# A two-layer decoder on one core: three score banks and one helper bank, with parts of the projections on POOL

### Which function is being tuned?

```python
x = x + L0_attn(layernorm(x))          # 16 heads of 8, rotary
x = x + L0_xattn(ctx, ctx, layernorm(x), mask)   # 16 heads of 8
x = x + L0_ffn(layernorm(x))           # expert choice, 8 experts + shared, 128 -> 512 -> 128
x = x + L1_attn(layernorm(x))          # 16 query heads, one k and v
x = x + L1_xattn(layernorm(x), ctx)    # 8 heads of 64
x = x + L1_ffn(layernorm(x))           # top 2 of 8 experts + shared (residual on the normalised x)

def _layernorm(x, axis=-1, eps=1e-05):
    m = jnp.mean(x, axis=axis, keepdims=True)
    v = jnp.var(x, axis=axis, keepdims=True)
    return (x - m) / jnp.sqrt(v + eps)

# rotary, layer 0
q_rot = jnp.concatenate([-q2, q1], axis=-1)
return (q * cos + q_rot * sin, k * cos + k_rot * sin)
```

### What was edited?

The score ring grows from 2 to 3 banks and the helper ring shrinks from 2 to 1. The normalisation's last step (`ln2`) goes from DVE to POOL. In self-attention 0 a projection and its product with the permuted weights (for the rotary sum) were one step with two helper banks; they are now two steps, `perm` and `proj`, with one bank each. DVE still multiplies by the cosine and the sine, POOL takes the sum, and for all projections POOL makes the f16 rounding (`ch`) that ACT made.

```diff
-NST, NMX, NMI, NPT, NQS = 2, 3, 2, 8, 3
+NST, NMX, NMI, NPT, NQS = 3, 3, 1, 8, 3
...
     def self_project(ph, b):
         rope = ph == SELF0
-        return [(("proj", ph, b, "q"), 1 + rope), (("proj", ph, b, "k"), 1 + rope), (("v", ph, b), 1)]
+        halves = [[(("perm", ph, b, which), 1)] if rope else [] for which in "qk"]
+        return halves[0] + [(("proj", ph, b, "q"), 1)] + halves[1] + [(("proj", ph, b, "k"), 1), (("v", ph, b), 1)]
...
+                if kind == "ln2":
+                    ph, b = args
+                    k = nth[key]
+                    pool.wait_ge(sem("rstd_ready"), k + 1)
+                    if k >= 2:
+                        helper_filled(pool, helper_of[("xT",) + norms[k - 2]])
+                    for t in range(QT):
+                        last = eng.tensor_scalar(xn[:, k % 2, t, :], x[:, b * QT + t, :], mv[:, t, 0:1], rstd[:, t:t + 1],
+                                                 ALU.subtract, ALU.mult)
+                    last.then_inc(sem("xn_ready"), 1)
...
+                    if ph == SELF0:
+                        pool.wait_ge(sem("rope_ready"), 2 * done(kind, *args))
+                        if nth[key]:
+                            pool.wait_ge(sem("cl_ready"), nth[key])
+                        eng.tensor_tensor(cf[:], rope[:, 0], rope[:, 1], ALU.add).then_inc(sem("cf_ready"), 1)
+                    pool.wait_ge(sem("cf_ready"), done(kind, *args))
+                    eng.tensor_copy(ch[:, qk, 0:m], cf[:, 0:m]).then_inc(sem("ch_ready"), 1)
...
-                    if ph == SELF0:
-                        act.wait_ge(sem("cf_ready"), done(*key))
-                    else:
+                    if ph != SELF0:
...
-                    copy(ch[:, qk, 0:m], cf[:, 0:m]).then_inc(sem("ch_ready"), 1)
+                        act.sem_inc(sem("cf_ready"), 1)
...
-                        names = [name, name[:2] + "p0"] if ph == SELF0 else [name]
-                        for k, nm in enumerate(names):
-                            helper_free(hb + k)
-                            three(mi[:, (hb + k) % NMI, :], w(nm), w(nm, 1), xh[:, b], xl[:, b])\
-                                .then_inc(sem("helper_filled"), 1)
+                        helper_free(hb)
+                        three(o, w(name), w(name, 1), xh[:, b], xl[:, b]).then_inc(sem("helper_filled"), 1)
+                elif kind == "perm":
+                    ph, b, which = args
+                    once("pack_low", needs_pack[ph])
+                    helper_read(pe, helper_of[("xT", ph, b)])
+                    name = f"w{which}p0"
+                    helper_free(hb)
+                    three(o, w(name), w(name, 1), xh[:, b], xl[:, b]).then_inc(sem("helper_filled"), 1)
...
-                elif kind == "ln2":
-                    ph, b = args
-                    k = nth[key]
-                    dve.wait_ge(sem("rstd_ready"), k + 1)
-                    if k >= 2:
-
-                        helper_filled(dve, helper_of[("xT",) + norms[k - 2]])
-                    for t in range(QT):
-                        last = eng.tensor_scalar(xn[:, k % 2, t, :], x[:, b * QT + t, :], mv[:, t, 0:1], rstd[:, t:t + 1],
-                                                 ALU.subtract, ALU.mult)
-                    last.then_inc(sem("xn_ready"), 1)
...
+                elif kind == "perm":
+                    helper_filled(dve, hb)
+                    dve.wait_ge(sem("const_loaded"), 16)
+                    if nth[key]:
+                        dve.wait_ge(sem("cf_ready"), nth[key])
+                    eng.tensor_tensor(rope[:, 1], o, cst("sin"), ALU.mult).then_inc(read_sem(hb), 1)
                 elif kind == "proj" and args[0] == SELF0:
                     ph, b, which = args
-                    helper_filled(dve, hb + 1)
+                    helper_filled(dve, hb)
...
-                    eng.tensor_tensor(rope[:, 1], mi[:, (hb + 1) % NMI, :], cst("sin"), ALU.mult).then_inc(read_sem(hb + 1), 1)
+                    helper_read(dve, helper_of["perm", ph, b, which])
                     helper_read(dve, hb)
-                    helper_read(dve, hb + 1)
-                    if nth[key]:
-                        dve.wait_ge(sem("cl_ready"), nth[key])
-                    eng.tensor_tensor(cf[:], rope[:, 0], rope[:, 1], ALU.add).then_inc(sem("cf_ready"), 1)
+                    dve.sem_inc(sem("rope_ready"), 2)
```

### What does the profiler show before the change?

One profiled execution on the slowest core, in us unless ns is written; L12 is line 12 of the kernel. 1 busy time (PEld: TensorE's weight loads), 2 busy tenths in 40 slices (PEclk: granted clock), 3 DMA queues, 4 the chain that ended last, 5 costly groups with the idle time before them and its releaser, 6 DMA issues.

```text
span 1285.0 us, 25343 instructions
## 1 busy us (share of the span) xinstructions
PE 1100.6 (86%) x8859; PEld 577.5 (45%) x8859; DVE 979.7 (76%) x2154; ACT 850.2 (66%) x1503; POOL 327.2 (25%) x304
## 2 busy tenths in 40 slices
PE   5897888888999777799977988898789988799998
PEld 1222222224554455566743222222157765566666
DVE  4889797943443687999979688878466546899998
ACT  2675666775666666688853677777644446688886
POOL 3103010030000553466532000000000004465553
PEclk8887898988999799999988799999999998899999
DMA  3100000000000000000000000000000000010001
GB/s 127 65 1 1 1 20 1 1 2 1 2 1 1 19 20 20 20 28 30 21 1 19 2 1 1 1 1 2 1 1 1 2 9 19 20 30 20 28 12 35
DMA packets 13795, 18.83 MB, mean 15 GB/s; under 512 B 1563, under 2 KB 8219, under 8 KB 13544
## 3 DMA queue, kind: packets, MB, share of 16 engines
q1 hardware_dynamic: 13672, 17.20, 4.3%
HBM read 16.15 MB, written 1.05 MB: 13 GB/s over the span
## 4 chain that ended last, share of the span: by engine, by line
PE 42%; DVE 26%; issue 9%; ACT 7%; POOL 1%; DVEq 0%; ACTq 0%; POOLq 0%
DVE x L1439 9%; PE pv L1043 7%; DVE cross L597 4%; PE st L1019 4%; PE mx L993 4%; ACT pt L836 2%; DVE on L597 2%; PE mi L1050 2%; PE mx L920 2%; DVE xn L1238 1%; PE mx L922 1%; PE mx L921 1%; PE st L920 1%; PE st L922 1%; PE st L921 1%
## 5 line engine op out<-in xcount | busy, mean ns | idle before, releaser
L836 ACT ACTIVATE pt<-st 128x512 f32<-128x512 f32 (+1 forms) x608 | 337.7, 596 | 158.2 <-PE st L1019 92.5
L1275 DVE TENSOR_REDUCE mneg<-mx 128x1 f16<-128x512 f32 x512 | 324.4, 686 | 54.3 <-PE mx L993 52.9
L877 ACT ACTIVATE pt<-st,b 128x512 f32<-128x512 f32 x288 | 198.0, 688 | 101.3 <-PE st L922 89.2
L1019 PE MATMUL st<-qs,ks 32*128 32x512 f16 x512 | 162.4, 404 | 48.2 <-ACT pt L836 36.2
L686 POOL TENSOR_TENSOR rstd<-veps,minus_half 128x4 f32<-128x4 f32 x24 | 24.2, 1010 | 552.7 <-DVE veps L1229 552.6
L920 PE MATMUL mx<-w2h,cross 128*128 128x128 f16 x768 | 143.1, 223 | 24.7 <-DVE x L1447 23.9
L597 POOL TENSOR_TENSOR cross<-pt,cross 128x512 f16<-128x512 f32 x102 | 125.1, 1233 | 153.5 <-ACT cross L756 150.3
L993 PE MATMUL mx<-ks,qs 32*128 32x512 f16 x512 | 149.8, 410 | 9.2 <-DVE mneg L1275 7.4
L1043 PE MATMUL pv<-pt,va 128*32 128x512 f32 x1024 | 154.0, 677 | 2.3 <-ACT pt L836 2.3
L1439 DVE SCALAR_TENSOR_TENSOR x<-b,gate,x 128x128 f32<-128x128 f32 x240 | 153.3, 639 | 0.7 <-DVE x L1423 0.2
L922 PE MATMUL mx<-w2h,cross 128*128 128x128 f16 x768 | 142.9, 223 | 0.0
(11 more groups left out here) (201 smaller groups left out, 2121.8 us busy)
## 6 DMA issues: line engine op xcount, KB each, us to landing
w1f<-in_w SPq DMA_DIRECT2D x18, 256.0 KB, 2.6
w2f<-in_w SPq DMA_DIRECT2D x18, 256.0 KB, 2.6
wf<-in_pack SPq DMA_DIRECT2D x1, 1416.0 KB, 5.9
b<-in_b SPq DMA_DIRECT2D x18, 64.0 KB, 3.0
x<-in_x SPq DMA_DIRECT2D x4, 256.0 KB, 7.2
out_x<-x SPq DMA_DIRECT2D x4, 256.0 KB, 2.4
const<-in_const SPq DMA_DIRECT2D x1, 852.0 KB, 6.6
const<-in_const SPq DMA_DIRECT2D x1, 669.0 KB, 4.2
```

Of the source, the lines that this page charges most:

```text
L836: eng.activation(pt[0:rows, t % NPT, :], st[0:rows, u % NST, :], ACT.Exp, scale=scale)\
L877: eng.activation(hid[:, unit % 2, ft, :], st[:, u % NST, :], ACT.Gelu_apprx_tanh, bias=b1[:, int(ph == FFN1), e, ft:ft + 1]).then_inc(sem( ...
L1019: mm(st[:, u % NST, :], ks[r, ks_slot[ph, n], tile(kt)], qs[r, slot_of[ph, n], :], start=True, stop=True)\
L1275: eng.tensor_reduce(mneg[:, n % 2, qt, r:r + 1], mx[:, u % NMX, :], AX.X, ALU.max, negate=True)\
```

### How fast was the old version?

| | |
|---|---|
| median of 3 runs | 1295.06 us (1286.02 to 1300.44) |
| the profiled execution's own time | 1286.77 us |
| its span | 1285.0 us |
| granted TensorE clock, mean | 0.936 |
| PE busy | 1100.6 us (86%) |
| DVE busy | 979.7 us (76%) |
| ACT busy | 850.2 us (66%) |
| POOL busy | 327.2 us (25%) |

### What happened to the run time?

Run time went up by 4.2%.

The changed kernel takes 1346.32 us (median, 1341.57 to 1350.60), against 1290.62 us for the kernel before in the same comparison. The ratio is 1.042, with a 95% interval of 1.0341 to 1.0500: slower. The profiled execution took 1350.60 us, its span is 1348.8 us and its mean granted clock 0.924.

A forecast was written before the change was run, and what follows sets the result against it. The prediction took TensorE's in-order waits, for exponentials and for readers of the single helper bank, as deciding. It summed 1295 - 28 (score bank) + 57 (costs) to 1324 us, discounted to 1315 us, range 1280 to 1342.

The forecast's parts named there:

- Slower, for the reason given: Whole kernel: with one helper bank, TensorE's next helper product waits until the first is read; slower by over 1%, chance 0.58.
- The third score bank, 25 to 30 us in the two self-attentions: Both self-attentions: a third bank removes most of 36.2 us of score waits, part returning at the product; 25 to 30 us gained.
- Self-attention 0, 16 us for the transposes and 8 us for the projections: Query spread waits about 1.0 us more in 16 groups, 16 us; projections as five helper fills instead of three, 8 us.
- Cross-attention 0, 19 us for the helper bank: Transposes, shift and query spread meet on the one helper bank in all 16 groups, some 1.2 us each: 19 us lost.
- The start, context and routing, 3 us each: Head of the kernel some 3 us longer; context and routing cost 3 us through the single helper bank.
- Cross-attention 1, 8 us: Cross-attention 1: one helper fill per head, read by two engines in turn, costs 8 us.
- The discount from 1324 to 1315 us: Whole kernel: part of the helper waits falls into time TensorE idles anyway, so 1315 us is taken instead of 1324.
- The normalisation and the longer chain on POOL, 3 us at the start and else "about even": Normalisation leaves VectorE, mostly where it had slack; rotary sum and rounding lengthen POOL's chain; start 3 us longer, rest about even.

### Why was the prediction right in direction and wrong in size?

**The main cause.** The kernel got slower because one helper bank is left. PE works in order, so each helper product waits until every reader of the last is done. With 2 score banks in both, the kernel takes 1379.03 us with one helper bank and 1295.93 us with two: 83 us. The third score bank gives 33 us of it back (1346.32 us with it, 1379.03 us without). The work moved to POOL is worth next to nothing on the whole: with it alone the kernel took 1295.93 us, ratio 1.0027 to the kernel before. The three make the change: 1293 + 3 + 83 - 33 = 1346 us.

**Slower, for the reason given: right.** The prediction added up some 57 us of cost, nearly all for the one helper bank, and 28 us of gain from the score bank. The forecast was 1315 us, within 1280 to 1342 us; measured were 1346.32 us.

**The third score bank, 25 to 30 us in the two self-attentions: right in size, partly in place.** It is worth 33 us by the medians and 24 us between the traced executions, 17 us of these in the two self-attentions. Waits of scores for exponentials fell from 36.2 to 4.3 us. The prediction expected a part back as the product's own wait for the exponential; that rose only from 2.3 to 5.1 us. More came back where it was not looked for: waits of raw scores for VectorE's maxima rose from 7.4 to 18.2 us.

**Self-attention 0, 16 us for the transposes and 8 us for the projections: somewhat too much.** With 2 score banks the stage takes 260.4 us with one helper bank and 243.1 us with two, 17 us. The projections were not three fills before, as the prediction has it, but five fills in three steps; what changed is that each now waits for the reader of the one ahead. The spread of the queries now waits 0.88 us for the transposes, where 1.0 us was forecast.

**Cross-attention 0, 19 us for the helper bank: right.** 139.6 against 123.3 us in the same pair of kernels, 16 us.

**The start, context and routing, 3 us each: small terms.** In the same pair the start takes 6 us longer (44.9 for 38.8 us) and the feed-forward with the context and the routing 3.5 us.

**Cross-attention 1, 8 us: this is the step that failed.** It costs 45 us in the same pair of kernels: 54.8 against 28.9 us in the change to it and 116.5 against 97.2 us in the stage. These 37 us too little are more than the whole miss of 31 us (1346.32 - 1315). The prediction saw that two engines read each fill in turn, but priced it as a small wait beside other work. Two things were missed. First, at the change to the stage query steps stand close together, with only three other helper steps among the first ten. In the kernel before, VectorE's reads of them came 1.00 us apart in pairs. With one bank no step is shorter than fill, ScalarE's 0.60 us and VectorE's 0.69 us in turn, which with the hand-overs is 2.24 us at full clock. Second, PE had half its clock in this loop for nearly all of its length, and most steps took 2.94 us. With unused matmuls put into PE's waits it kept the full clock and did ten steps in 27.3 us, against 35.4 us with the clock down and 16.1 us in the kernel before: 11 us by the loop, 8 us by the clock. And with a second bank given to every other query of this stage alone, the kernel fell from 1379.03 to 1356.20 us, nearly all of it in the change to the stage (35.7 for 54.8 us). Of the 19 us in the stage proper it took back 2 us; what makes up the rest was not shown.

**The discount from 1324 to 1315 us was wrong.** It was meant for helper waits that fall into time in which PE idles anyway. From two helper banks to one, with 2 score banks in both, PE's waits ahead of the helper bank rose by 66 us (102.1 to 168.5 us), and the kernel's time by 83 us. On the whole nothing of them was hidden.

**The normalisation and the longer chain on POOL, 3 us at the start and else "about even": right on the whole, by two errors that cancel.** The moves alone made the start 2.7 us longer, cross-attention 0 by 9.5 us and self-attention 1 by 7.9 us, and self-attention 0 shorter by 20.5 us. PE waits for the normalised x 47.2 us, for 26.0 us before. Yet with the normalisation back on VectorE the kernel took 1346.99 us, no less. Four tiles take POOL 3.14 us and VectorE, left alone, 1.12 us. In the changed kernel, having the normalisation on POOL costs 2 us each at the start and in cross-attention 0 and 4 us in feed-forward 1, and saves 8 us in self-attention 0 (256.7 us, for 265.0 us with it on VectorE).

### What carries over to other kernels?

A ring of PSUM banks that is read by two engines in turn can be worth a second bank even if its fills are few: find the stretch where its fills stand closest together, and compare their distance with fill plus all reads. Price a bank that is taken away there, not by its share of all waits. And where PE is put into such a fill-and-read loop, allow for its work in that loop at the lower clock: here a step took 2.94 us for 2.24 us.

### What did the runs show of the hardware that was not expected?

VectorE can stand still for nearly as long as a POOL instruction lasts. In the kernel before, the last step of the normalisation for four tiles took 1.12 us in one place and 6.33 us in another, where POOL was splitting weights. VectorE's rows of the timeline, and between them POOL's:

```profile
113.34 6.33 DVE L1238 TENSOR_SCALAR xn<-x,mv,rstd 128x128 f32<-128x128 f32 x4
```

```profile
113.72 5.61 POOL L675 TENSOR_TENSOR wl<-wf,wh 128x2832 f16<-128x2832 f32 x1 [1.59 <-ACT wh L756]
```

```profile
176.04 1.12 DVE L1238 TENSOR_SCALAR xn<-x,mv,rstd 128x128 f32<-128x128 f32 x4
```

At 102.72 us four tiles took 4.22 us, while POOL was setting buffers to a constant. With the normalisation on POOL, it stands in the same queue as the splitting and VectorE goes on with its maxima. Self-attention 0 is 20 us shorter with the moves alone (243.1 for 263.6 us). How much of that is this stall was not tested by itself: the stalls seen here add up to 8 us (6.33 and 4.22, less 1.12 each), and in the kernel with one helper bank the normalisation alone is worth 8 of the 15 us that the moves save in this stage (271.7, 265.0 and 256.7 us with all work back, the normalisation back, and none back). The Trainium skill, SBUF — State Buffer, section SBUF: two separate sides, says that VectorE and GpSimd share one pair of ports under an exclusive lock that is held for a whole instruction, and that a VectorE instruction takes part in it if it is in a 2-port mode or, against a GpSimd instruction that reads SBUF, has two inputs there. The 6.33 us beside a POOL instruction of 5.61 us agree with such a lock; in which mode VectorE ran, the trace does not show.

The half clock came with short waits. In the change to cross-attention 1 PE was granted 1.2 GHz from 940.6 to 995.2 us, while its matmuls were busy for 36.9 of these 54.6 us and none of its waits was longer than 1.50 us. There the clock had fallen 6 us before the first query step, at the end of self-attention 1. In the kernel with 2 score banks and 1 helper bank PE began the loop at the full clock (966.4 us) and lost it inside, at 970.7 us, until 1008.3 us. In the kernel before it was down from 928.2 to 935.0 us, into the same steps, and came back while they ran. With the unused matmuls in the waits, none of them over 1.22 us, the full clock stayed for the ten steps. The Trainium skill, TensorE: Matmul & The Clock Gate, section A second HAM failure mode: psum-queue depth-cycling, tells of a kernel that cycles through PSUM banks, whose clock goes up and down because PE idles for short times between groups of matmuls. The trace agrees that waits this short can go with the half clock; it differs in that the clock stayed down for 55 us.
